# A second layer's row turn regrouped into nine steps, with the next row's way in inside it and the squares on ScalarE

**Trace summary.** The page is one execution under the profiler, slowest core; times in us unless marked ns, Lnnn a source line. Parts: engine busy times, 40 slices in busy tenths (PEclk is TensorE's granted clock), DMA queues, the critical chain, the costliest instruction groups (busy, mean ns, idle before and its releaser), DMA issues. The chain is left out here.

```text
span 3136.5 us, 60190 instructions
## 1 busy us (share of the span) xinstructions
PE 2624.6 (84%) x23772; PEld 1550.9 (49%) x23772; DVE 2258.4 (72%) x5843; ACT 1509.2 (48%) x2444; POOL 846.7 (27%) x591
## 2 busy tenths in 40 slices
PE   0488997997998998899798899979997848988886
PEld 0144544554554554454454454546665634554554
DVE  4787887877877878778787788755665434688776
ACT  1565764765765766666576576424331012222221
POOL 1533343243333333433333324200000312111100
PEclk6699998998999999999999999989886888999998
DMA  3243144054055055044124314314001651021100
GB/s 93 78 115 78 44 133 102 8 156 115 2 149 129 2 135 142 2 124 113 42 78 122 79 38 133 75 55 169 28 21 57 229 174 47 15 74 41 41 7 20
DMA packets 154230, 256.00 MB, mean 82 GB/s; under 512 B 26687, under 2 KB 99032, under 8 KB 145368
## 3 DMA queue, kind: packets, MB, share of 16 engines
q1 hardware_dynamic: 150878, 243.77, 28.0%
q0 software_dynamic: 3072, 8.39, 0.8%
HBM read 156.34 MB, written 95.79 MB: 80 GB/s over the span
## 5 line engine op out<-in xcount | busy, mean ns | idle before, releaser
L894 ACT ACTIVATE eb<-bank,small 128x512 f32<-128x512 f32 x512 | 352.8, 689 | 557.7 <-DVE junk L947 555.0
L820 PE MATMUL bank<-kT,qbd 128*32 128x512 f16 x6144 | 432.6, 387 | 61.7 <-ACT eb L894 61.5
L947 DVE TENSOR_SCALAR_CACHE_REDUCE junk<-bank 128x512 f16<-128x512 f32 x512 | 350.7, 685 | 166.8 <-PE bank L820 152.5
L840 PE MATMUL bank<-feat,kron 128*128 128x512 f16 x1536 | 425.4, 387 | 0.0
L956 DVE SCALAR_TENSOR_TENSOR pb<-bank,eb 128x512 f32<-128x512 f32 x512 | 350.5, 685 | 11.2 <-issue 9.7
L852 PE MATMUL bank<-ident,pb 128*128 128x128 f32 x2048 | 320.1, 280 | 18.1 <-DVE pb L961 17.8
L961 DVE TENSOR_SCALAR pb<-pb,small 128x512 f32<-128x512 f32 x512 | 321.9, 629 | 18.0
L852 PEld LDWEIGHTS bank<-ident,pb 128*128 128x128 f32 x2048 | 256.9, 144 | 140.2 <-DVE pb L961 61.1
L906 ACT ACTIVATE ptT<-bank 128x512 f32<-128x512 f32 x512 | 305.1, 596 | 5.7 <-PE bank L852 5.4
L862 PE MATMUL bank<-ptT,vv 128*64 128x64 f32 x8192 | 277.9, 229 | 0.7 <-ACT ptT L906 0.7
L838 PE MATMUL bank<-sepB,sepA 128*128 128x512 f16 x512 | 202.0, 394 | 86.3 <-DVE pb L956 84.3
(11 more groups left out here) (294 smaller groups left out, 4353.4 us busy)
## 6 DMA issues: line engine op xcount, KB each, us to landing
feat_scratch<-stage SPq DMA_DIRECT2D x64, 1024.0 KB, 6.4
feat<-feat_scratch SPq DMA_DIRECT2D x64, 1024.0 KB, 10.7
stage<-in_boxT SPq DMA_DIRECT2D x32, 256.0 KB, 16.3
w1e<-in_w1T SPq DMA_DIRECT2D x8, 1024.0 KB, 6.5
w2e<-in_w SPq DMA_DIRECT2D x8, 1024.0 KB, 10.2
stage<-in_ctxT SPq DMA_DIRECT2D x8, 512.0 KB, 21.8
stage<-in_boxT SPq DMA_DIRECT2D x32, 128.0 KB, 14.4
xin<-in_x SPq DMA_DIRECT2D x8, 512.0 KB, 11.3
```

What stands on the lines that cost most here:

```text
L820: last = pe.matmul(Sb[t % 2][32 * i:32 * i + 32, :], qbd[:, g, x, i, j, :], kT[:, y, 4 * g + i, :], start=(x == y), stop=(x == 1))
L840: last = pe.matmul(G, kron[:, x, HT * g:HT * (g + 1), :].rearrange("p h i -> p (h i)"), feat[:, q % SLOTS, j, y, :], start=False, stop=(x ...
L894: act.activation(eb[:, t % 2, :], Sb[t % 2][:, :], ACT.Exp, bias=small[:, t % 2, 3:4], scale=LOWER).then_inc(s["exp"])
L947: dve.tensor_scalar(junk[:, t % 2, :], Sb[t % 2][:, :], -LOWER, None, ALU.mult, ALU.min, accum_out=small[:, t % 2, 3:4]).then_inc(s["top"])
```

**Starting point.**

- median of three runs: 3135.71 us (3135.18 to 3141.86)
- profiled execution, its own time: 3138.28 us
- its span: 3136.5 us
- TensorE busy over the span: 2624.6 us (84%)
- VectorE busy: 2258.4 us (72%)
- ScalarE busy: 1509.2 us (48%)
- GpSimd busy: 846.7 us (27%)
- squares of the feed-forward, L2000, on VectorE: 64 of 685 ns (median)
- relu, L1902, on ScalarE: 64 of 597 ns

**Reference program.**

```python
# end of layer 0
y2 = _ln(y1 + _moe(y1, ...), ln2_g, ln2_b)      # x = x1 + tanh(g) * y2, x1 the stream ahead of this block
# layer 1, attention on the context (normalised x in)
q = Q @ WQ.T + bQ;  k = K @ WK.T + bK;  v = V @ WV.T + bV
attn = softmax(einsum('bqd,bkd->bqk', q, k) / sqrt(256))
Z = einsum('bqk,bkd->bqd', attn, v)
out = tile(Z, (1, 1, 8)) @ Wl.T + bl
# layer 1, feed-forward (normalised x in), then 5 steps of a spiking neuron
h = square(relu(einsum('bsd,fd->bsf', x, W_fc)))   # 1024 features
y = einsum('bsf,df->bsd', h, W_proj)
# mem = 0.9*mem + y, spike where mem > 1, count of spikes / 5
```

**Patch.** A turn has nine steps in place of twelve. The feed-forward of row n-1 takes one block of features in each of steps 0 to 7, its projection follows two steps behind the block, and the last two projections stand in step 8. The row's scores come first in the turn; the layer norm, transposes and query product of row n+1 (its way in) stand in steps 2, 3, 6 and 7 of turn n, and the expert sum's norm of row n+2 shares one root chain with the third norm of row n (`leave_dve`). The squares go from VectorE to ScalarE, right behind each relu. The product with the gain and the sum with y1 go from VectorE to GpSimd. The third norm writes a tile of its own, `xm`; `xb` has five buffers in place of three. The matrix products, exponentials and spiking steps stay the same in number and size.

```diff
-                STEPS = 12
-                FFN_AT = {0: (0,), 1: (1, 2), 2: (3,), 3: (4,), 7: (5,), 8: (6,), 10: (7,)}
-                SPIKES_AT = {2: 2, 3: 2, 4: 1, 5: 1, 6: 3, 7: 2, 8: 3}
+                STEPS = 9
+                SPIKES_AT = {0: 2, 1: 2, 2: 1, 4: 3, 5: 3, 7: 1, 8: 2}
+                RING = 5
...
                 def front_pe(n, k):
...
+                    if 0 <= n < B:
+                        if k in (0, 1):
+                            scores_pe(n, (2 * k, 2 * k + 1))
+                        if k in (2, 3):
+                            weights_pe(n, (2 * k - 4, 2 * k - 3))
+                        if k == 4:
+                            context_pe(n)
+                        if k == 5:
+                            output_pe(n)
+                        if k == 8:
+                            leave_pe(n)
+                    if n + 1 < B:
+                        if k == 6:
+                            enter_pe(n + 1)
+                        if k == 7:
+                            queries_pe(n + 1)
...
                 def ffn_pe(m, k):
-                    for i in FFN_AT.get(k, ()):
...
+                    if k < NF:
...
+                        matmul(bank[k % 2][:, :], [(wfc[:, c, k * P:(k + 1) * P], yT[:, m % 2, c, :])
                                                    for c in range(C)]).then_inc(l["f_mm"])
-                        if i:
-                            project_pe(m, i - 1)
-                    if k == STEPS - 1:
-                        project_pe(m, NF - 1)
+                        if k >= 2:
+                            project_pe(m, k - 2)
+                    else:
+                        for i in (NF - 2, NF - 1):
+                            project_pe(m, i)
...
                 def ffn_act(m, k):
...
+                        act.activation(hb[:, k, :], bank[k % 2][:, :], ACT.Relu).then_inc(l["relu"])
+                        act.wait_ge(l["relu"], NF * m + k + 1)
+                        act.activation(hb[:, k, :], hb[:, k, :], ACT.Square).then_inc(l["h"])
...
-                def ffn_dve(m, k):
-                    for i in FFN_AT.get(k, ()):
-                        dve.wait_ge(l["relu"], NF * m + i + 1)
-                        dve.tensor_tensor(hb[:, i, :], hb[:, i, :], hb[:, i, :], ALU.mult).then_inc(l["h"])
...
+                def leave_dve(n):
+                    x, r = xb[:, n % RING], moe[:, n % 2]
+                    ends = (0 if n >= 0 else 1, 2 if n + 2 < B else 1)
+                    if n + 2 < B:
+                        dve.wait_ge(l["sum"], n + 3)
...
+                        spread_dve(1, lambda t: r[:, t, :], n + 2)
+                    if n >= 0:
                         dve.wait_ge(l["xbl"], n + 1)
                         for t in range(KT):
                             dve.wait_ge(l["l_mm"], 2 * n + t // 2 + 1)
                             dve.scalar_tensor_tensor(x[:, t, :], (A, Bk)[t // 2][:, t % 2 * D:(t % 2 + 1) * D],
                                                      esum[:, n % 2, t:t + 1], x[:, t, :], ALU.mult,
                                                      ALU.add).then_inc(l["x3"])
...
+                        spread_dve(0, lambda t: x[:, t, :], n)
...
+                    root_dve(l["root4"], n + 2, mv[:, cut, :, 1], var[:, cut, :], rstd[:, cut, :], half[:, cut, :])
...
+                            normal_dve(xm[:, t, :], x[:, t, :], 0, t).then_inc(l["xm"])
...
+                def front_dve(n, k):
+                    if 0 <= n < B:
+                        if k in (0, 1):
+                            top_dve(n, (2 * k, 2 * k + 1))
+                        if k == 5:
+                            dve.wait_ge(l["exp"], QB * (n + 1))
+                            dve.reciprocal(esum[:, n % 2, :], esum[:, n % 2, :]).then_inc(l["rec"])
+                            dve.wait_ge(l["rec"], n + 1)
+                    if k == 6 and n < B:
+                        leave_dve(n)
+                    if 0 <= n + 1 < B:
+                        enter_dve(n + 1, k)
+                    if k == 7 and n + 2 < B:
+                        share_dve(n + 2)
...
                 def fetch_pool(n):
...
+                    pool.wait_ge(parity("moe", n), 64 * (n // 2 + 1))
+                    for t in range(KT):
+                        pool.tensor_scalar(moe[:, n % 2, t, :], moe[:, n % 2, t, :], gain[:, KT * n + t:KT * n + t + 1], 1.0,
+                                           ALU.mult, ALU.mult).then_inc(l["share"])
+                    pool.wait_ge(l["share"], KT * (n + 1))
+                    pool.tensor_tensor(moe[:, n % 2, :, :], moe[:, n % 2, :, :], y1r[:, n % 2, :, :], ALU.add).then_inc(l["sum"])
```

More of the change, by code:

```diff
@@ L1764, in build @@
                 dots = sb(ctx, "dots", [P, D])
[L1765 to L1769, removed]
+                stat = sb(ctx, "stat", [P, 3, KT, 6])
+                mv = sb(ctx, "mv", [P, 3, KT, 2])
+                rstd = sb(ctx, "rstd", [P, 3, KT])
+                var = sb(ctx, "var", [P, 3, KT])
+                half = sb(ctx, "half", [P, 3, KT])
                 shift = sb(ctx, "shift", [P, KT])
@@ L1774, in build @@
                 none = sb(ctx, "none", [1, S], F16)
-                l = Signals(nc, ctx, "row_even row_odd ctx_even ctx_odd moe_even moe_odd out0 out1 out2 x1_b sum stat "
-                            "aggr root yg xb xn xn_tr xT q_mm q1 dot shift S max top exp p_tr pT z_mm zT l_mm xbl rec "
+                l = Signals(nc, ctx, "row_even row_odd ctx_even ctx_odd moe_even moe_odd out0 out1 out2 out3 out4 x1_b share sum "
+                            "stat2 stat3 stat4 aggr2 aggr3 aggr4 root3 root4 yg xb xn xm xn_tr xT q_mm q1 dot shift S max top exp p_tr pT z_mm zT l_mm xbl rec "
                             "x3 y_tr yT f_mm relu h pr_mm y spike spiked none", "l_", r)
@@ L1781, in parity @@
                     return l[name + ("_even", "_odd")[n % 2]]
-                def front_pe(n, k):
[L1786 to L1824, removed]
@@ L1826, in turn_pe, with scores_pe @@
-                def turn_pe(signal):
+                def scores_pe(n, tiles):
+                    pe.wait_ge(l["q1"], C * (n + 1))
+                    pe.wait_ge(parity("ctx", n), 32 * (n // 2 + 1))
+                    if n and tiles[0] == 2:
+                        pe.wait_ge(l["yT"], C * n)
+                    for t in tiles:
+                        matmul((A, Bk, Cb, Db)[t][:, :], [(q1[:, c, t * P:(t + 1) * P], ctxT[:, n % 2, c, :])
+                                                          for c in range(C)]).then_inc(l["S"])
@@ new lines, in weights_pe, with context_pe @@
+                def weights_pe(n, tiles):
+                    for t in tiles:
+                        pe.wait_ge(l["exp"], QB * n + t + 1)
+                        for kt in range(KT):
+                            last = pe.transpose((A, Bk, Cb, Db)[t][:, kt * P:(kt + 1) * P],
+                                                pr[:, t, kt * P:(kt + 1) * P], ident[:, :])
+                        last.then_inc(l["p_tr"])
+                def context_pe(n):
+                    pe.wait_ge(l["pT"], QB * (n + 1))
+                    for c in range(C):
+                        matmul((Cb, Db)[c][:, :], [(ctxr[:, n % 2, kt, c * P:(c + 1) * P], pT[:, kt, :])
+                                                   for kt in range(KT)]).then_inc(l["z_mm"])
@@ new lines, in output_pe, with enter_pe @@
+                def output_pe(n):
+                    pe.wait_ge(l["zT"], C * (n + 1))
+                    for t in range(QB):
+                        last = matmul((A, Bk)[t // 2][:, t % 2 * D:(t % 2 + 1) * D],
+                                      [(zT[:, c, t * P:(t + 1) * P], wvl[:, c, :]) for c in range(C)])
+                        if t % 2:
+                            last.then_inc(l["l_mm"])
+                def enter_pe(n):
+                    pe.wait_ge(l["xn"], KT * (n + 1))
+                    if n:
+                        pe.wait_ge(l["zT"], C * n)
+                    turn_pe(l["xn_tr"], xn)
@@ new lines, in queries_pe, with leave_pe @@
+                def queries_pe(n):
+                    pe.wait_ge(l["xT"], C * (n + 1))
+                    if n:
+                        pe.wait_ge(l["x3"], KT * n)
+                    for c in range(C):
+                        matmul((A, Bk)[c][:, :], [(wqk[:, j, c * P:(c + 1) * P], xT[:, j, :])
+                                                  for j in range(C)]).then_inc(l["q_mm"])
+                def leave_pe(n):
+                    pe.wait_ge(l["xm"], KT * (n + 1))
+                    pe.wait_ge(l["xT"], C * min(n + 2, B))
+                    turn_pe(l["y_tr"], xm)
@@ L1827, in turn_pe @@
+                def turn_pe(signal, rows):
                     for c in range(C):
                         for t in range(KT):
-                            last = pe.transpose((Cb, Db)[c][:, t * P:(t + 1) * P], xn[:, t, c * P:(c + 1) * P], ident[:, :])
```

(174 more changed lines are left out.)

42 lines of the change are left out of this document (16 added, 26 removed).

**Outcome.** The kernel now needs 2.7% less time.

The changed kernel takes 3052.13 us (median of four runs, 3047.11 to 3060.79) against 3137.66 us before: a ratio of 0.9729, 95% interval 0.9703 to 0.9755. That is 85.5 us less; the prediction was 3062 us.

The account below looks back on a forecast made before the run. TensorE, together with its waits for VectorE, was taken to bound the turns. From 3135.7 us, 72 for seven full turns and 7 for the last stretch came off, 5 for the first rows' way in went on: about 3062 us, range 3046 to 3087.

Parts of the forecast that it names:

- the mechanism of the turns: Eight near-equal turns at the kernel's end: TensorE's waits for normalized row and square go, clock stays high; 72 us less.
- the last stretch: Final 67.9 us of the kernel: loses about 7 us, as squares no longer stand between spike steps on VectorE.
- the entry: First rows' way in, now longer through GpSimd: costs about 5 us.
- Squares off VectorE: In each turn, squares of 5.4 us leave VectorE; ScalarE gets eight of about 0.6 us and stays far from full.
- The turn: One full turn of about 64.8 us: falls to 54.5 us, 10.3 us less, with TensorE's products some 53 us.
- The slow stretch: TensorE behind a pause in a turn: runs slowly, eight projections taking 3.62 us there and 2.00 us elsewhere.
- The rival to the other side: In each turn, GpSimd passes and ScalarE's strict order add waits over 10 us; kernel near 3150 us; slower given 0.03.

**Why the prediction was right, and where its sizes were off.**

**The direction and the size.** Forecast: 3062 us, 74 us less than the 3135.7 us it started from, range 3046 to 3087. Measured: 3052.13 us, 85.5 us less than the 3137.66 us that the kernel before took beside it. Direction and the mechanism of the turns were right; the last stretch was wrong. Part of the nearness is luck: the turns gave 15.7 us more than forecast, the last stretch and the entry together 8.2 us less.

**The main cause.** It was the order of TensorE's work against VectorE's chains. In a turn of 64.8 us TensorE had no work for 8.7 us and ran 3.8 us longer over the rest at a clock of 0.95. After the change it is busy in all of 52.40 us at 1.00. Two runs bound the cause from both sides:

- With the new order kept, and only the third norm's transposes put right behind the output product again, a full turn averaged 58.2 us and the kernel took 3103.9 us: about 52 us of the 85.5 us were gone by that one move.
- With the new order kept and the squares put back on VectorE, each one step behind its relu, the seven turns took 368.3 us (361.4 us in the changed kernel) and the kernel took 3057.2 us, a ratio of 0.9744 to the kernel before, where the changed kernel has 0.9729. So the squares' move to ScalarE is nearly dispensable in this order.

How the rest of the gain divides between the next row's way in and the other regrouping is not shown; no run moved the way in alone.

**Squares off VectorE.** The prediction listed them as 5.4 us off a loaded engine and said that waits for squares would go. They went, but load was not the main reason. In the old order the move to ScalarE alone took the kernel to 3097.8 us, 43.9 us less; a wait of 2.91 us for the third norm stayed, and one of 2.32 us for the next row's norm came up. In the new order with each square directly at its relu, VectorE idled 2.45 us for one relu and held up the update of the row; the seven turns averaged 55.6 us and the kernel took 3080.9 us. One step later in the same queue, the kernel took 3057.2 us. The gains do not add, since order and move remove some of the same waits. With the late squares VectorE was busy for 49.4 us of a turn of 54.3 us, and their move to ScalarE was worth about 5 us by the medians. The Trainium skill, "Perfetto Trace Analysis", section "Optimizing Scalar/DVE Operations", says that offloading work to ScalarE may make sense if VectorE is saturated. That agrees: VectorE was nearly full there, not quite, and the offload gave little.

**The turn.** Forecast 54.5 us, measured 52.40 us. The forecast put the products at some 53 us and added 1.5 us for waits that might be left. None was: 52.40 us of products in 52.40 us. The first of the seven turns went from 61.8 to 47.0 us, as TensorE has 136 matmuls in it in place of 168; most of what is gone from it stands in the last stretch now. Turns and last stretch together lost 89.0 us, where the forecast had 79.

**The slow stretch.** The prediction read from eight projections, 3.62 us behind the wait of 3.47 us and 2.00 us elsewhere, that TensorE runs slowly behind such a pause. But the 2.00 us stand right behind a wait of 3.33 us. The clock fell behind one of the two waits only, as the last section shows; with the waits gone it stayed at 1.00.

**The last stretch.** Forecast 7 us less, measured 67.9 to 66.6 us, 1.3 us less. This is the step that failed. It took the squares between spike steps for the cost. But the last row's own spike steps had no square among them before either; from TensorE's last product to the end it is 21.9 us before and 22.1 us after. What the squares and the norm did hold up was TensorE, which waited twice before that product, 7.3 us together:

```profile
3075.70 1.97 PE L1829 MATMUL bank<-ident,xn 128*128 128x128 f32 x8 [3.46 <-DVE xn L1930]
...
3105.25 2.90 PE L1840 MATMUL bank<-wpr,hb 128*128 128x256 f32 x8 [3.82 <-DVE hb L2000]
```

These waits went. What the forecast left out is that the new order puts more of the feed-forward of the row before behind the last update: 166 matmuls in place of 127, 44.54 us of TensorE's time in place of 38.50 us, with no idle time in between. So the way to the last product took 44.5 us after 46.0 us. The covered transposes come later for the last row, 11.8 us behind its update in place of 7.1 us, but that is not the price: with the transposes put right behind the output product, the same 166 matmuls took longer, 46.46 us, TensorE waited 3.04 us again, and the stretch took 71.5 us.

**The entry.** Forecast 5 us more, measured 7.5 us more, and part of the first turn's time besides. With the gain and the sum put back on VectorE the way to the first row's update took 59.4 us, against 58.4 us before the change and 65.9 us with them on GpSimd. The way to the second row's update was 12.5 us shorter in all, at equal turns afterwards, and the kernel took 3043.9 us. So the entry's growth comes from GpSimd's passes and hardly from the order. They delay the first sum, and GpSimd's adds stall VectorE's root chain: in the first turn two of its instructions took 2.30 and 2.27 us, where 0.17 us is usual, and TensorE waited 5.43 us for the third norm behind that chain, against 1.22 us with the gain and the sum on VectorE:

```profile
2621.74 2.30 DVE L1077 TENSOR_SCALAR rstd<-var 128x8 int32<-128x8 int32 x1
2624.07 2.27 DVE L1079 TENSOR_SCALAR rstd<-rstd 128x8 int32<-128x8 int32 x1
...
2629.61 1.97 PE L1857 MATMUL bank<-ident,xm 128*128 128x128 f32 x8 [5.43 <-DVE xm L1962]
```

**The rival to the other side.** It feared that GpSimd's passes would hold up VectorE and that ScalarE's strict order would make relu and square wait behind exponentials, with over 10 us of new waits a turn. The first does happen, in single instructions of 2 to 3.3 us. In the first turn it reached TensorE, as said. In the six full turns VectorE was busy for at most 43.6 of 52.4 us, and TensorE waited for nothing. ScalarE was 20.7 us busy in a turn, and no projection waited for a square.

**What to carry to other kernels.**

Where one engine is nearly full and waits at a few points for a chain on another, put at least that chain's length in independent work between its start and its use; here 14.6 us of other work stood over a chain of 8 us, with no work added. In a strict queue, ask of each instruction what it waits for and what stands behind it: squares one step too early cost 3 us a turn. Work moved off an engine with slack can bring nothing, as the gain and the sum did in the full turns, and can cost at the start, where nothing hides it (12.5 us here). Before you judge the first or last stretch of a regrouped loop, count what work has moved into it.

**What the runs showed of the hardware.**

**The clock can fall behind a wait of TensorE of 2 to 3.5 us, and need not.** Of the kernel before, the stages around the 3.47 us wait, and with the waits of 1.33 and 3.33 us in the third:

```profile
2876.20:2881.60 5.40, 1.96 (x9) 1.33 (x7) 4.95 (x25) 0.60 (x1) 0.02 (x1) 0.94 1.00 317
2881.60:2888.00 6.40, 6.38 (x18) 5.04 (x19) 6.30 (x16) 2.15 (x4) 2.77 (x1) 0.52 0.31 108
2888.00:2900.00 12.00, 7.34 (x22) 3.49 (x21) 11.21 (x45) 1.92 (x4) 0.81 (x1) 1.00 0.00 0
2900.00:2939.00 39.00, 38.45 (x135) 23.35 (x135) 26.11 (x41) 11.10 (x22) 7.33 (x5) 1.00 0.05 14
```

For 6.4 us behind the 3.47 us wait the granted clock is 0.52, close to the lower level of 1.2 GHz, so that eight transposes took 1.97 us in place of 1.04. Around and behind the others it stayed at 1.00, though TensorE was busy in only 7.34 of the 12.00 us. An estimate from these figures: the lacking 0.48 of 6.40 us is 3.1 us. So a wait of about the same length cost its own time in one place and nearly twice that in another. In the new order with the third norm's transposes uncovered the clock was 0.71 for 5.9 us behind a wait of 3.08 us. The length of the wait alone does not decide it: in the old order with only the squares moved, the clock was 1.00 behind a wait of 2.91 us and 0.72 behind one of 2.32 us in the same turn. What does decide it is not shown.

```profile
2921.73:2926.00 4.27, 4.27 (x20) 3.21 (x21) 4.01 (x17) 2.17 (x4) 0.00 (x0) 1.00 0.00 0
2936.21:2942.20 5.99, 5.99 (x20) 3.83 (x21) 5.60 (x11) 2.31 (x4) 2.47 (x1) 0.72 0.00 0
```

**A GpSimd add holds up VectorE instructions that have nothing to do with it.** VectorE and GpSimd in the entry of the changed kernel:

```profile
2577.89 0.16 DVE L1084 TENSOR_TENSOR half<-half,rstd 128x4 f32<-128x4 f32 x1
2577.93 2.34 POOL L2112 TENSOR_TENSOR moe<-moe,y1r 128x1024 f32<-128x1024 f32 x1
2578.08 2.20 DVE L1086 SCALAR_TENSOR_TENSOR rstd<-half,rstd 128x4 f32<-128x4 f32 x1
2580.22 2.34 POOL L2113 TENSOR_TENSOR x1r<-x1r,bbc 128x1024 f32<-128x1024 f32 x1
2580.32 2.26 DVE L1082 SCALAR_TENSOR_TENSOR half<-var,rstd 128x4 f32<-128x4 f32 x1
```

Two instructions on four elements per partition took 2.20 and 2.26 us in place of 0.16, each to the end of the add that ran. It goes the other way too: in a full turn, GpSimd's add of a bias to `xb` took 3.26 us where it had begun beside a VectorE instruction with two inputs, against 2.34 us. The Trainium skill, "SBUF — State Buffer", section "Who interferes with whom", says that a VectorE instruction with two SBUF inputs contends with a GpSimd instruction that reads SBUF, that the shared ports are an exclusive lock, and that the order of issue decides who blocks. The rows agree: 2.20 and 2.26 us when GpSimd was first, 3.26 us on GpSimd when VectorE was.
